# Edge lists loaded in pieces, edge tables built first, ten normalised tiles moved into the keys loop

## The chip, the cores and the metric

The kernel runs on one core of a Trainium2 chip, with TensorE (PE), VectorE (DVE), ScalarE (ACT), GpSimd (POOL), SyncE (SP) and 16 DMA engines. The metric is the device time of one execution in microseconds: the median of the runs.

## The reference

Two layers over 3125 nodes with 256 features and 53125 edges (sorted by destination, self loops among them). With x the stream and LN a normalisation of each row:

```python
xn = layernorm(x)
x = x + relu(segment_sum(edge_weight[:, None] * xn[src], dst) @ W0 + b0)   # messages
      + rms(linear_attention(rms(xn)) @ w_out + b_out) + xn                # mixer
x = x + moe(layernorm(x))            # 8 experts, 2 chosen, 256 wide, gelu
xn = layernorm(x)
x = x + xn @ w1.T + segment_sum((xn @ w3.T + b3)[src], dst) @ w2.T         # second messages
      + linear_no_attn(xn) + mlp(layernorm(...))
x = x + slice_attention(layernorm(x))
```

The change touches only the preparation for the first line: the normalisation of the rows, the tables of the edges, and the keys and queries of the first mixer.

## The kernel before

**Tiles.** The nodes are 25 tiles of 125 rows (TK = 125, T = 25). Rows are loaded and stored in 5 blocks of 5 tiles (NB, BT); a block is moved by two DMAs, rows 0 to 112 and 112 to 125. `X` holds the stream, `XN` its normalised tiles. The edges are 416 chunks of 128, five chunks to a group, so 84 groups; 83 of them are full.

**Edge tables.** The three lists dst, src and edge_weight are laid out with one group per partition (640 numbers each), in the buffers `e_i` and `e_f`, which are views of `KQ`. SP loads each list with one DMA of 83 partitions and one for the rest of 5 numbers (L551). Before this, DVE fills partitions 64 to 84 (L1499 to L1501), since the last group is padded, and SP waits for the last of these three fills. DVE's `indices()` makes each edge's place within a window of 96 nodes of its group, PE turns the lists to chunk form (15 transposes), and DVE's `tables()` copies them out as `src_i`, `dst_r` and `w_e`. `x_cnt` counts edges that fit no window; there are none to do with these inputs.

**Statistics.** For each block, DVE's `block_stats` waits for the block of x and takes mean and variance (L1652 to L1660), POOL raises to the power -1/2 (L654), and `block_bias` makes the shift (L1667). ACT's `normed(t)` (L1258) writes tile t of `XN`. SP stores each block of `XN` to the table in HBM once its five tiles are done (L567), and behind the last store issues the two loads of the experts' weights, 2 MB each.

**Keys loop.** `k_step` runs 27 steps on PE, ACT and DVE: step s takes tile s (transposes, and ACT's copy at L1249), tile s - 1 (the product with `Wg` on PE, DVE's maximum L1710 and shift L1714, ACT's copy L1277 and exponential L1279) and tile s - 2 (sum and scaling on DVE, transposes on PE, ACT's copy into `KQ`). Each engine runs its own part in program order. At the steps of `K_GROUPS`, PE also sums one group of messages: DVE has made the five one-hot matrices (L1538), POOL has gathered the five chunks of rows from the table (L663), PE multiplies (20 matmuls) and DVE adds the result to `HT` (L1552). POOL starts to gather when all ten stores of the table have landed, and has a ring of 24 chunks.

**After it.** One phase each follows for the attention's context and its folding, with two groups and one group in them; then the mixture of experts, 25 tiles of 8 slots, where the other groups are spread over the slots (`M_CUM`, which depends on the number of groups before it and not on their steps). POOL keeps three groups ahead. Layer 1 is built in the same way from a second table. A phase ends with a semaphore that all its engines raise.

The order of the work on every engine is written out by hand; no planner orders it.

Of the kernel before, what the change touches and what calls it, by code (L numbers as in the profile page):

```python
# [17 lines left out]
EC = 128  # L18
# [26 lines left out]
    return min(NG, -int(-(TK * (t + 1) + BACK) // STEP))  # L45


K_GROUPS = (10, 14, 18, 22, 26)
CTX_GROUPS = (1, 4)
FOLD_GROUPS = 1  # L50
G0 = len(K_GROUPS) + len(CTX_GROUPS) + FOLD_GROUPS
# [48 lines left out]
def build(nc, x, src, dst, edge_weight, W0g, b0g, wqkv, mem_kv, wout0, bout0, gout0, gpre, router, we1, be1,  # L100
# [15 lines left out]
    with ExitStack() as ctx:  # L116
# [323 lines left out]
        def half(t, n=T):  # L440

            return (t // 2, t % 2) if 0 <= t < n else None
# [102 lines left out]
        @block.sync  # L545
        def _(sp):
            for s in t_st:
                sp.sem_inc(s.s, s.credit)

            def load(o, i, s):  # L550
                sp.dma_start(o, i).then_inc(s.s, 16)  # L551

            sp.wait_ge(*s_pad.done(1))
            at = FULL * GK * EC
            for o, v in ((e_i[:, 1], dst), (e_i[:, 0], src), (e_f[:, 2], edge_weight)):
                load(o[0:FULL], v[0:at].rearrange("(g k e) -> g k e", k=GK, e=EC), s_idx)
                load(o[FULL:NG, 0, 0:REST], v[at:E].rearrange("(a e) -> a e", a=1), s_idx)
            xr = x.rearrange("(b t p) d -> b p t d", b=NB, p=TK)
            for b in range(NB):
                for lo, hi in ((0, 112), (112, TK)):  # L560
                    load(X[lo:hi, b * BT:(b + 1) * BT, :], xr[b, lo:hi], s_x[b])

            tr_ = table[0].rearrange("(b t p) d -> b p t d", b=NB, p=TK)
            for b in range(NB):
                sp.wait_ge(*a_xs.done(BT * (b + 1)))
                for lo, hi in ((0, 112), (112, TK)):
                    sp.dma_start(tr_[b, lo:hi], XN[lo:hi, b * BT:(b + 1) * BT, :]).then_inc(a_st.s, 16)  # L567
            load(w1, we1.rearrange("e (c p) n -> p e c n", p=128), s_w12)
            load(w2, we2.rearrange("e (c p) n -> p e c n", p=128), s_w12)

            sp.wait_ge(*ended(1))
            load(W0, W0g.rearrange("(c p) n -> p c n", p=128), s_w0)
            for o, i in ((r_g1, g1w1), (r_g2, g1w2), (r_g3, g1w3), (r_x, Wx), (r_o, Wo)):
                load(o, i.rearrange("(c p) n -> p c n", p=128), s_w)
            for o, i in zip(r_q32, (Wq, Wk, Wv)):
                for a in range(4):
                    load(o[32 * a:32 * a + 32, :], i, s_w)
            load(r_b, every(ln1b, 128), s_w)

            def store_t(j, u):  # L580

                sp.wait_ge(*t_pr.done(2 * j + u + 1))
                sp.dma_start(table[1][cols(2 * j + u), :], t_prb[u]).then_inc(t_st[u].s, 16)
            tiles(sp, store_t)


            sp.wait_ge(*ended(3))
            load(l_rawb.rearrange("p (c n) -> p c n", c=NHID), Wm1.rearrange("(c p) n -> p c n", p=128), l_raw)
            load(l_bb, every(ln2b, 128), l_row)
            for i, v in enumerate((bo, bm2)):  # L590
                load(rows[:, i, :], every(v, TK), l_row)
            load(f_wx[:, :, :], Wsx.rearrange("(c p) n -> p c n", p=128), f_w)
            for a in range(2):
                load(f_raw[64 * a:64 * a + 64, :], Wsl, f_w)
            load(f_temp, every(temp.rearrange("a h b c -> (a h b c)"), 128), f_w)
            load(f_bsl, every(bsl, TK), f_w)

            sp.wait_ge(*l_ev.done(NHID))
            sp.wait_ge(*l_b.done(NHID))
            load(l_rawb.rearrange("p (c n) -> p c n", c=C), Wm2.rearrange("(c p) n -> p c n", p=128), l_raw)  # L600


            sp.wait_ge(*ended(7))
            load(g_wfx, Wfx.rearrange("(c p) n -> p c n", p=128), g_w)
            load(g_wout, Wout.rearrange("(c p) n -> p c n", p=128), g_w)
            for i, v in enumerate((Wsq, Wsk, Wsv)):
                for a in range(2):
                    load(g_raw[64 * a:64 * a + 64, i, :], v, g_w)
            load(g_bfx, row(bfx), g_w)
            load(rows[:, 0, :], every(bout, TK), g_w)  # L610

            def store_h(j, u):

                sp.wait_ge(*h_ob.done(2 * j + u + 1))
                sp.dma_start(out[cols(2 * j + u), :], h_obb[u]).then_inc(h_st[u].s, 16)
            tiles(sp, store_h)

            sp.wait_ge(*h_st[0].done(T // 2 + 1))
            sp.wait_ge(*h_st[1].done(T // 2))
# [608 lines left out]
        def _(act):  # L1228
# [29 lines left out]
                nc.scalar.activation(XN[0:TK, t, :], tile(X, t), ACT.Identity, scale=LN[:, 0, one(t)],  # L1258
                                     bias=NMR[:, one(t)]).then_inc(a_xs.s, 1)

            for t in range(T):
                normed(t)
            act.wait_ge(*s_tab.done(3))
            act.wait_ge(*x_n.done(1))
# [1 line left out]
            def k_step(s, a, b, c):  # L1266
                if a:
                    t, u = 2 * a[0] + a[1], a[1]
                    act.wait_ge(*k_T.done(t + 1))

                    act.wait_ge(*k_L.free(t))
                    copy(a_xTb[u], blocks(u, 128, TK)).then_inc(k_yT.s, 1)
                if b:
                    t, u = 2 * b[0] + b[1], b[1]

                    act.wait_ge(*k_sub.done(t + 1))
                    nc.scalar.activation(k_kb[u], bank(2 + u, TK, 128, 128), ACT.Copy, scale=LN[:, 1, one(t)])\  # L1277
                        .then_inc(k_k.s, 1)
                    nc.scalar.activation(k_qb[u], k_qb[u], ACT.Exp, scale=LN[:, 1, one(t)]).then_inc(k_exp.s, 1)  # L1279
                if c:  # L1280
                    t, u = 2 * c[0] + c[1], c[1]
                    act.wait_ge(*k_KT.done(t + 1))
                    copy(KQ[:, 0:2, cols(t)], blocks(4 + u, 128, TK)).then_inc(k_KQ.s, 1)
            for s in range(T + 2):
                k_step(s, half(s), half(s - 1), half(s - 2))
            act.drain().then_inc(phase, 1)
            act.wait_ge(*ended(0))
# [207 lines left out]
        def _(dve):  # L1495
            v = nc.vector
            for s in (x_off, x_acc, c_er[0], k_sub, m_x, m_acc, q_lg, e_h, e_x, f_x, f_lg, h_ob):
                dve.sem_inc(s.s, s.credit)
            v.memset(e_i[64:NG, 0], 0)  # L1499
            v.memset(e_f[64:NG, 2], 0.0)  # L1500
            v.memset(e_i[64:NG, 1], -1).then_inc(s_pad.s, 1)  # L1501
            v.memset(rt[:, :, :], -1.0)

            once = Steps(dve, dve_steps, 0, passed)
# [93 lines left out]
            once.done(v.tensor_copy(x_low[:, :], x_lowi[:, :]))  # L1598
            def indices():

                dve.wait_ge(*s_idx.done(6))
                v.tensor_copy(e_f[:, 0:2], e_i).then_inc(s_rel.s, 1)
                dve.wait_ge(*s_rel.done(1))

                d, d0 = e_f[:, 1], x_low[:, :]
                once.done(v.tensor_tensor(d0, d0, e_f[:, 1, 0, 0:1], ALU.max))
                v.tensor_scalar(small[0:NG, 56:57], d0, FAR, None, ALU.add)
                once.done(v.tensor_scalar(e_rel, d, d0, None, ALU.subtract))  # L1610
                once.done(v.tensor_scalar(e_bad, e_rel, 0.0, None, ALU.is_lt))
                once.done(v.scalar_tensor_tensor(out=e_bad, in0=e_rel, scalar=float(W), in1=e_bad, op0=ALU.is_ge,
                                                 op1=ALU.max))
                v.scalar_tensor_tensor(out=d, in0=e_bad, scalar=small[0:NG, 56:57], in1=e_rel, op0=ALU.mult, op1=ALU.add)\
                    .then_inc(s_rel.s, 1)
                v.tensor_reduce(x_left[:, :], e_bad.rearrange("g k e -> g (k e)"), AX, ALU.add).then_inc(x_n.s, 1)
# [29 lines left out]
            def block_stats(b):  # L1646

                blk = slice(b * BT, (b + 1) * BT)
                plainly(s_x[b].done(1))
                sa.tile(b)  # L1650
                for i in range(BT):
                    sa.issued(v.bn_stats(bs[:, i, :], tile(X, b * BT + i)))  # L1652
                sa.settle(plain=True)
                for i in range(BT):
                    sa.issued(v.bn_aggr(MV[:, b * BT + i, :], bs[:, i, :]))
                sa.settle()
                sa.done(v.tensor_scalar(LN[:, 0, blk], MV[:, blk, 1], EPS, None, ALU.add))
                sa.done(v.reciprocal(LN[:, 1, blk], LN[:, 0, blk]))
                sa.done(v.tensor_tensor(LN[:, 1, blk], LN[:, 1, blk], MV[:, blk, 1], ALU.mult))
                v.tensor_scalar(LN[:, 1, blk], LN[:, 1, blk], float(D), 1e-24, ALU.mult, ALU.max).then_inc(a_var.s, 1)  # L1660
                sa.end()
# [6 lines left out]
                                       op0=ALU.mult, op1=ALU.mult).then_inc(a_nm.s, 1)  # L1668

            for b in range(NB):  # L1670
                block_stats(b)
                if b == 0:
                    indices()
                if b:
                    block_bias(b - 1)
                if b == 1:
                    tables()
                if b == 2:
                    vectors()
            block_bias(NB - 1)  # L1680
            v.tensor_scalar(RP1[:, :], LN[:, 0, :], 1.0, None, ALU.add).then_inc(a_r1.s, 1)
# [446 lines left out]
```

## Time and profile before

| | us |
|---|---|
| median of 3 runs | 1599.66 (1599.17 to 1599.88) |
| the profiled execution | 1598.13 |
| its span, first to last instruction | 1596.2 |
| PE busy | 1415.1 (89%) |
| DVE busy | 893.6 (56%) |
| ACT busy | 538.7 (34%) |
| POOL busy | 925.2 (58%) |
| mean granted TensorE clock | 0.967 of full speed |

Busy times are of the profiled execution. A profile divides it into 40 slices, lists each engine's instructions in order of time, with the idle time before them and what ended it, and gives the share of the 16 DMA engines that was busy in any stretch.

### The profile page before, as it was taken

To read this page: it belongs to the slowest core of one execution; us is meant where nothing else is said; L and a number is where in the kernel's file an instruction comes from. 1 tells how busy PE (TensorE), PEld (TensorE's weight loads), DVE (VectorE), ACT (ScalarE), POOL (GpSimd) and SP (SyncE) were. 2 spreads that over 40 slices of the span, in tenths; PEclk is the share of its full clock that TensorE was granted. 3 is DMA by queue.
4 is the path that set the end of the run, shared out by engine and by line. 5 is a ranking of instruction groups with operands and counts; after the bars stand their busy time and mean duration, and the time that the engine had idled before them with its cause. 6 is when DMAs were issued, how large, how long until landed. Compare 5 with 4: busy or idle time off the path is not lost. (4 is left out here: it accounts for less than half of the span.)

```text
span 1596.2 us, 26875 instructions
## 1 busy us (share of the span) xinstructions
PE 1415.1 (89%) x9242; PEld 1233.4 (77%) x9242; DVE 893.6 (56%) x2993; ACT 538.7 (34%) x1463; POOL 925.2 (58%) x1006
## 2 busy tenths in 40 slices
PE   0387799999999999999958979789999999999579
PEld 0266689999999999989845668588888888888357
DVE  0674466666666666666528864246555666556412
ACT  0452234434343443334414321013434334434210
POOL 1374476666667566765116657567777767676030
PEclk9999899999999999999989999699999999999869
DMA  3642332333233232322004323223332323232102
GB/s 90 181 151 67 97 90 80 94 89 94 77 90 90 87 89 77 104 77 82 8 10 131 109 80 106 80 83 90 87 89 84 95 78 90 87 89 82 32 7 74
DMA packets 64885, 135.52 MB, mean 85 GB/s; under 512 B 15996, under 2 KB 37108, under 8 KB 64750
## 3 DMA queue, kind: packets, MB, share of 16 engines
q0 software_dynamic: 39936, 109.11, 23.6%
q1 hardware_dynamic: 23612, 23.74, 4.9%
q8 instruction: 75, 1.23, 0.3%
q10 hardware_dynamic: 1202, 0.95, 0.2%
q14 instruction: 60, 0.49, 0.1%
HBM read 124.14 MB, written 9.60 MB: 84 GB/s over the span
## 5 line engine op out<-in xcount | busy, mean ns | idle before, releaser
L663 POOL DMA_INDIRECT big<-table,src_i x416 | 409.9, 985 | 181.0 <-issue 91.7
L663 POOL DMA_INDIRECT KQ<-table,src_i x416 | 397.1, 955 | 139.8 <-issue 109.4
L757 PE MATMUL pb<-stg,big 128*128 128x125 f32 x2400 | 314.5, 278 | 0.5 <-ACT stg L1249 0.5
L757 PEld LDWEIGHTS pb<-stg,big 128*128 128x128 f32 x2400 | 292.1, 193 | 6.4 <-issue 1.0
L1359 ACT ACTIVATE stg<-pb,vT 128x125 f32<-128x125 f32 x400 | 123.9, 362 | 284.0 <-PE pb L757 283.6
L757 PEld LDWEIGHTS pb<-onehot,big 128*128 128x128 f32 x1664 | 201.7, 194 | 16.8 <-DMA big<-table,src_i 7.5
L757 PE MATMUL pb<-onehot,big 128*128 128x96 f32 x1664 | 204.7, 277 | 6.1 <-DMA big<-table,src_i 5.4
L757 PEld LDWEIGHTS pb<-onehot,KQ 128*128 128x128 f32 x1664 | 198.3, 192 | 14.7 <-issue 11.3
L757 PE MATMUL pb<-big,stg 128*125 128x256 f32 x800 | 205.9, 380 | 0.4 <-ACT stg L1359 0.4
L757 PE MATMUL pb<-onehot,KQ 128*128 128x96 f32 x1664 | 198.1, 274 | 1.2 <-issue 0.6
L1885 DVE SCALAR_TENSOR_TENSOR X<-pb,rt,X 125x256 f32<-125x256 f32 x200 | 96.5, 483 | 166.3 <-PE pb L757 163.5
L757 PEld LDWEIGHTS pb<-big,stg 128*125 128x125 f32 x800 | 136.6, 188 | 13.6 <-ACT stg L1359 0.8
L1538 DVE TENSOR_SCALAR onehot<-iota,dst_r,w_e 128x96 f32<-128x96 f32 x416 | 110.9, 341 | 2.2 <-issue 1.3
L757 PE MATMUL pb<-WA,fsx 128*125 128x512 f32 x200 | 97.2, 610 | 1.4 <-ACT fsx L1249 1.4
L757 PE MATMUL pb<-big 128*125 128x256 f32 (+2 forms) x416 | 96.6, 383 | 0.0
L1552 DVE TENSOR_TENSOR HT<-HT,pb 128x192 f32 x168 | 58.4, 348 | 55.4 <-PE pb L757 54.7
L757 PEld LDWEIGHTS pb<-big 128*125 128x125 f32 (+1 forms) x416 | 77.3, 193 | 11.3 <-issue 0.9
L1541 DVE TENSOR_SCALAR onehot<-iota,dst_r 128x96 f32<-128x96 f32 x416 | 84.6, 279 | 0.3 <-issue 0.2
L761 PE MATMUL pb<-ident,stg 125*128 125x125 f32 (+3 forms) x264 | 53.1, 287 | 28.7 <-DVE stg L1522 9.7
L1441 ACT ACTIVATE big<-pb,small 128x125 f32<-128x125 f32 x200 | 59.5, 363 | 41.4 <-PE pb L757 41.1
L761 PEld LDWEIGHTS pb<-ident,stg 125*128 125x128 f32 (+3 forms) x264 | 36.4, 164 | 47.1 <-DVE stg L1522 19.0
L649 POOL TENSOR_TENSOR st<-st,neghalf 125x1 f32<-125x1 f32 x75 | 42.6, 573 | 47.8 <-DVE st L1517 46.7
(284 smaller groups left out, 1858.9 us busy)
## 6 DMA issues: line engine op xcount, KB each, us to landing
KQ<-table,src_i POOLq DMA_INDIRECT x416, 2.8
big<-table,src_i POOLq DMA_INDIRECT x416, 2.8
big<-in_L_ffn_w_dram SPq DMA_DIRECT2D x2, 2048.0 KB, 13.2
table<-tq SPq DMA_DIRECT2D x25, 125.0 KB
out_dram<-stg SPq DMA_DIRECT2D x25, 125.0 KB
X<-in_x_dram SPq DMA_DIRECT2D x5, 560.0 KB
table<-XN SPq DMA_DIRECT2D x5, 560.0 KB
stg<-in_L_mix_W_dram SPq DMA_DIRECT2D x2, 1024.0 KB, 5.2
```

Of the source, the lines that this page charges most:

```text
L649: nc.gpsimd.tensor_tensor(st_[:, 8:9], st_[:, 7:8], neghalf[:, 0:1], ALU.pow).then_inc(out.s, 1)
L663: nc.gpsimd.indirect_dma_start(out=rings[layer][i], out_offset=None, in_=table[layer], in_offset=bass.IndirectOffsetOnAxis(ap=src_i[:, c:c ...
L757: return pe.matmul(o, l, r, start=start, stop=stop, skip_group_check=True)
L761: return pe.transpose(o, i, ident[0:k, 0:k])
L1359: ins = nc.scalar.activation(m_gb[e % 2][:, a, :], bank(e % 2, 128, TK, a * TK), ACT.Gelu, bias=vT[:, b:b + 1])
L1441: ins = nc.scalar.activation(e_gb[:, a, :], bank(2 + (a // 2) % 2, 128, TK, (a % 2) * TK), ACT.Gelu, bias=bm[:, a:a + 1])
L1538: ins = v.tensor_scalar(onehot[:, g % 2, k, :], iota[:, :], dst_r[:, one(c)], w_e[:, one(c)], ALU.is_equal, ALU.mult)
L1541: ins = v.tensor_scalar(onehot[:, g % 2, k, :], iota[:, :], dst_r[:, one(c)], None, ALU.is_equal)
L1552: v.tensor_tensor(o, o, i, ALU.add)\
L1885: v.scalar_tensor_tensor(out=Xt, in0=bank(2 + e % 2, TK, D), scalar=rt[:, u, e:e + 1], in1=Xt, op0=ALU.mult, op1=ALU.add).then_inc(m_acc.s, 1)
```

## The change

SP loads each list in three pieces, of partitions 0 to 64, 64 to 80 and 80 to 83, and its rest. The first piece of dst waits for nothing; the second piece of each list waits for that list's own fill, and the fills are put in the order of the loads. On DVE, `indices()` runs ahead of block 0's statistics, `tables()` behind block 0 and `vectors()` (scales of the weights) behind block 1. ACT normalises 15 tiles ahead of the keys loop and the other ten, two by two, at the head of its steps 0 to 4. The five groups of the keys loop stand at steps 13, 16, 19, 22 and 25 and not at 10, 14, 18, 22 and 26.

```diff
-K_GROUPS = (10, 14, 18, 22, 26)
+K_GROUPS = (13, 16, 19, 22, 25)
+K_LEAD = 15
...
-            sp.wait_ge(*s_pad.done(1))
             at = FULL * GK * EC
-            for o, v in ((e_i[:, 1], dst), (e_i[:, 0], src), (e_f[:, 2], edge_weight)):
-                load(o[0:FULL], v[0:at].rearrange("(g k e) -> g k e", k=GK, e=EC), s_idx)
+            for i, (o, v) in enumerate(((e_i[:, 1], dst), (e_i[:, 0], src), (e_f[:, 2], edge_weight))):
+                vg = v[0:at].rearrange("(g k e) -> g k e", k=GK, e=EC)
+                for lo, hi in ((0, 64), (64, 80), (80, FULL)):
+                    if lo == 64:
+                        sp.wait_ge(*s_pad.done(i + 1))
+                    load(o[lo:hi], vg[lo:hi], s_idx)
                 load(o[FULL:NG, 0, 0:REST], v[at:E].rearrange("(a e) -> a e", a=1), s_idx)
...
-            for t in range(T):
+            for t in range(K_LEAD):
                 normed(t)
...
             for s in range(T + 2):
+                for t in range(K_LEAD + 2 * s, min(K_LEAD + 2 * s + 2, T)):
+                    normed(t)
                 k_step(s, half(s), half(s - 1), half(s - 2))
...
-            v.memset(e_i[64:NG, 0], 0)
-            v.memset(e_f[64:NG, 2], 0.0)
             v.memset(e_i[64:NG, 1], -1).then_inc(s_pad.s, 1)
+            v.memset(e_i[64:NG, 0], 0).then_inc(s_pad.s, 1)
+            v.memset(e_f[64:NG, 2], 0.0).then_inc(s_pad.s, 1)
...
-                dve.wait_ge(*s_idx.done(6))
+                dve.wait_ge(*s_idx.done(12))
...
             for b in range(NB):
+                if b == 0:
+                    indices()
                 block_stats(b)
                 if b == 0:
-                    indices()
+                    tables()
                 if b:
                     block_bias(b - 1)
                 if b == 1:
-                    tables()
-                if b == 2:
                     vectors()
```

## Rows read from the trace of the kernel before

**Rows 1.** The page's 40 slices of the span, busy tenths of PE
```profile
PE   0387799999999999999958979789999999999579
```
**Rows 2.** Order of time, DVE, start; columns start, us, instruction, idle before
```profile
2.10 0.59 DVE L1499 MEMSET KQ<- 20x640 int32 x1 [2.10 <-issue]
...
3.45 0.59 DVE L1501 MEMSET KQ<- 20x640 int32 x1
...
40.10 1.73 DVE L1652 BATCH_NORM_STATS2 bs<-X 125x6 f32<-125x256 f32 x5 [35.47 <-DMA X<-in_x_dram]
...
43.17 0.82 DVE L1602 CAST KQ<-KQ 84x1280 f32<-84x1280 int32 x1
...
47.77 1.72 DVE L1652 BATCH_NORM_STATS2 bs<-X 125x6 f32<-125x256 f32 x5
...
63.14 0.16 DVE L1667 SCALAR_TENSOR_TENSOR NMR<-MV,LN 125x5 f32<-125x5 f32 x1
...
65.30 0.17 DVE L1667 SCALAR_TENSOR_TENSOR NMR<-MV,LN 125x5 f32<-125x5 f32 x1 [2.00 <-POOL LN L654]
```
**Rows 3.** Order of time, ACT, last tiles and first steps of the keys loop
```profile
63.33 5.02 ACT L1258 ACTIVATE XN<-X,NMR,LN 125x256 f32<-125x256 f32 x10 [0.56 <-DVE NMR L1667]
68.26 0.35 ACT L1249 ACTIVATE stg<-pb 128x250 f32<-128x250 f32 x1
71.19 0.38 ACT L1249 ACTIVATE stg<-pb 128x250 f32<-128x250 f32 x1 [2.58 <-PE pb L761]
...
73.78 0.38 ACT L1249 ACTIVATE stg<-pb 128x250 f32<-128x250 f32 x1 [1.67 <-PE pb L761]
...
75.59 0.38 ACT L1249 ACTIVATE stg<-pb 128x250 f32<-128x250 f32 x1 [0.45 <-PE pb L761]
76.29 0.37 ACT L1277 ACTIVATE stg<-pb,LN 125x128 f32<-125x128 f32 x1 [0.32 <-DVE stg L1714]
...
77.41 0.38 ACT L1249 ACTIVATE stg<-pb 128x250 f32<-128x250 f32 x1 [0.19 <-PE pb L761]
78.36 0.37 ACT L1277 ACTIVATE stg<-pb,LN 125x128 f32<-125x128 f32 x1 [0.57 <-DVE stg L1714]
```
**Rows 4.** Order of time, PE: list transposes, first and last group of the loop
```profile
47.36 2.30 PE L761 MATMUL pb<-ident,KQ 84*128 84x84 f32 x15
...
91.41 2.47 PE L757 MATMUL pb<-onehot,KQ 128*128 128x96 f32 x20 [0.56 <-DVE onehot L1538]
...
127.54 2.38 PE L757 MATMUL pb<-onehot,KQ 128*128 128x96 f32 x20
```
**Rows 5.** Order of time, SP's DMA issues of the start
```profile
4.07 0.99 SPq L551 DMA_DIRECT2D KQ<-in_dst_dram  x2
5.11 0.28 SPq L551 DMA_DIRECT2D KQ<-in_src_dram  x1
5.44 10.96 SPq L551 DMA_DIRECT2D KQ<-in_src_dram  x1
...
22.82 18.75 SPq L551 DMA_DIRECT2D X<-in_x_dram  x10
```
**Rows 6.** Stretches: length, busy PE PEld DVE ACT POOL, clock, DMA share, GB/s
```profile
12.00:26.00 14.00, 0.00 (x0) 0.00 (x0) 0.00 (x0) 1.28 (x1) 0.00 (x0) 1.00 0.07 26
...
28.20:29.20 1.00, 0.00 (x0) 0.00 (x0) 0.00 (x0) 0.00 (x0) 0.00 (x0) 1.00 1.09 332
```
**Rows 7.** DMA issues: KB and us from issue to landing
```profile
KQ<-in_L_gnn_W_dram SPq DMA_DIRECT2D x1, 256.0 KB, 2.6
```
**Rows 8.** The table's tile view, 50 to 80 us: ns, first and last start
```profile
L663 POOL DMA_INDIRECT KQ<-table,src_i x5: 946/948/1161, 74.5 to 79.7; - x5
...
DMA to landing us min/median/max: 5.9/5.9/6.0
```
**Rows 9.** Stretches, as in group 6: the mixture, and layer 1
```profile
175.60:820.80 645.20, 637.74 (x4484) 578.95 (x4483) 393.79 (x1398) 250.83 (x662) 393.61 (x437) 1.00 0.27 79
820.80:1596.20 775.40, 691.34 (x4286) 584.97 (x4284) 418.62 (x1279) 234.91 (x660) 461.23 (x493) 0.94 0.28 81
```

## The prediction

> **What bounds the kernel now.** I read the page first, and in it the slices of TensorE (PE) [rows 1]. Each slice is 40 us. The first has PE at 0, the next three at 3, 8 and 7, and from there to the end it is nearly always 9. So what the change can reach is the start: whatever is taken off the time before PE's long busy part comes off the total, if nothing behind it stands at a fixed time.
>
> Next the order of time of that start, engine by engine. VectorE (DVE) has its longest wait there, 35.47 us, and it ends with the landing of x's first block. From 40.10 (the statistics of block 0) it works without a gap until the fifth block's are done, and its last shift of the means (L1667) starts at 65.30, after 2.00 us of waiting for POOL's power [rows 2]. ACT then finishes its 25 normalised tiles at 63.33 + 5.02 = 68.35 and at once makes the first copy of the keys loop, which the trace has at 68.26 [rows 3]. PE's first group stands at 91.41 [rows 4]. The chain is therefore: x lands, DVE's chain, ACT's normalised tiles, keys loop, context, mixture.
>
> Why x lands so late is seen in the transfers. SP issues the lists of dst, src and weights from 4.07; the second half of src takes until 16.40, and the first load of x is issued at 22.82 [rows 5]. From 12 to 26 us the DMA share is 0.07 at 26 GB/s, while one microsecond of an x load of 112 rows shows 1.09 and 332 GB/s [rows 6]. One sixteenth is 0.0625: the lists of 83 partitions run on one of the 16 DMA engines. Three lists of 207.5 KB at 26 GB/s are 24 us on that engine, and x's share of it is behind them.
>
> **The lists in pieces.** 64, 16 and 3 partitions. No row shows a load of 64 or of 3 partitions; the nearest are 112 (all engines) and 83 (one). I take it that 64 and 16 spread as 112 does, and keep the other end as a rival. By the Trainium skill, page "DMA: Bandwidth & Descriptors", section "Why a DMA increments its semaphore by 16 and not by 1", a load runs on as many engines as the largest number up to 16 that divides the sizes of its slowest dimensions on both sides: 16, 16 and 3 for the pieces, 1 for 83. The rows agree for 83; by it the sum is the one I make here.
>
> Spread out, 0.64 MB at 332 GB/s is 2 us, so the issues count. There are 12 where there were 6. The first one (64 partitions of dst) no longer waits. The next wait ends with the first memset of DVE, 2.10 + 0.59 = 2.69, where before it ended with the third, 3.45 + 0.59 = 4.04 [rows 2]; the other two memsets end at 3.4 and 4.0, ahead of the issues that wait for them. The three undisturbed issues in [rows 5] (the two of dst, and the first of src ahead of 5.44) take some 0.45 each with their gap: (5.11 - 4.07) / 2 = 0.52 at most. Eleven by 0.45 from 2.7 is 7.6. From issue to landing a 256 KB load took 2.6 [rows 7]; for the last piece, far smaller, I take 2.2. The lists are there at 9.8, with 8.5 and 12.6 as ends (0.35 each and 2.0; 0.52 each, 2.6 and 1.6 for the loads of ACT's queue that run beside).
>
> x's loads are issued from about 8. Block 0 is first needed when the index work is done, at 9.8 + (47.77 - 43.17) = 14.4 [rows 2]. That is over 6 us for 0.64 MB, of which the engines move the large part in about 2. Each later block is wanted over 3 us after the one before it. So I cost x's landing at nothing; what hides it is DVE's index work. If x's block 0 came at 17, the end would move by 2.6.
>
> **DVE's order.** indices() goes ahead of block 0's statistics, tables() from behind block 1 to behind block 0, vectors() from behind block 2 to behind block 1. Nothing is added, so the chain from the first of these instructions to the start at 65.30 stays 25.2 us long. It started at 40.10 and now starts at 9.8: the last shift starts at 35.0, the fourth block's (63.14 before) at 32.8. Gain 30.3. The table transposes on PE took 2.30 us, from 47.36 [rows 4], and now have block 0's 3.1 us of statistics (40.10 to 43.17) to hide in.
>
> **ACT's tiles in the loop.** Before the loop stand 15 tiles, and the first step takes two more (15 and 16), which need only the fourth block's shift. One costs 5.02 / 10 = 0.50 [rows 3]. From 32.8 they end at 33.9, where the first copy comes: 68.26 - 33.9 = 34.3 earlier, 4.0 more than the chain alone gives. The other eight stand in steps 1 to 4, 1.0 us in each, ahead of the copy of that step. In step 1 and step 2 they fall into idle time (ACT waited 1.67 before the copy at 73.78, and 2.58 before that in the step before). In step 3 ACT had 0.45 before the copy and 0.32 before L1277: 0.25 is left over. In step 4 it had 0.19 and 0.57: 0.25 again [rows 3]. Sum +0.5. Nobody else waits for these tiles inside those steps: PE wants tile 15 only at step 15. Bounds: 0 and +2.0 (all of steps 3 and 4).
>
> **The gathers.** The last store of the table now waits for tile 24, in step 4. Its copy was at 77.41; with shift 34.3 and the delays the tile ends at 44.0. Before, it ended at 68.35, and POOL's first gather stood at 74.5, 6.2 later [rows 3, 8]. Now 50.2: the gathers come 24.3 earlier and not 34. The first five took 5.9 to 6.0 to land and are spaced by (79.7 - 74.5) / 4 = 1.3 [rows 8], beside the 4 MB of expert weights that SP issues behind the stores: the fifth is there at 50.2 + 5.2 + 6.0 = 61.4. The new list of groups puts group 0 at step 13: 91.41 - 34.3 + 0.5 + three plain steps of 2.07 (the copies at 75.59 and 77.41 are 1.8 apart in the fast start; from there L1277 repeats every 2.07, 76.29 to 78.36) = 63.8. So the group finds its rows, with 2.4 to spare, and that cover is thin. After it five gathers take 6.3 us and three steps with a group some 7.0. I cost this at 0; end +4.
>
> **The groups' places.** In the old list four groups lie between 91.41 and 127.54: 36.1 us for 16 steps, which at 2.07 would be 33.1, so a group costs 0.75 inside the loop [rows 4]. Now the fifth is inside it too (step 25 and not 26): +0.75, less about 0.5 at the tail, where DVE's one-hots held the last maximum. Take +0.3, ends -0.3 and +1.
>
> **The sum.** -30.3 - 4.0 + 0.5 + 0 + 0.3 = -33.5 at the end of the keys loop. Context, fold and mixture are started by the phase before them, the weights for the experts landed long before, and POOL's 55 gathers ahead of the mixture need 55 by 1.3, 72 us, from 50.2, while the mixture begins near 139, so in both kernels they are issued by then. The rest is the same work. The profiled execution took 1598.13 (span 1596.2 and 1.9 around it); the median is 1599.66, 1.5 above it. 1598.1 - 33.5 = 1564.6 for such an execution, and 1566 for the median.
>
> **Rivals.**
> - *Landings late.* ACT's queue moves its own megabyte in the same microseconds, so the lists land at 12.6, or x's block 0 at 17. The overlap speaks for it, the full share of [rows 6] against. +3: 1569.
> - *The gathers are the wait that takes the place of the old one.* Group 0 waits for its rows if they take 12 us to land instead of 6: 6 - 2.4 = +3.6, 1570. For it: 10 of the 34 us aren't given to the gathers.
> - *The pieces don't spread.* Then 24 us of one engine remain, lengthened by ACT's rows; lists at 36, index work till 40.6, and the chain's start gains 4, the tiles 4, less 0.8: 1592.
> - *Small loads pay one after another.* At 2.6 each, eleven from 2.7 land at 31: 21 later than I say, 1587. Against it: SP issued src at 5.11, while dst was still moving. The Trainium skill's page "DMA: Bandwidth & Descriptors", section "Anatomy of one DMA", gives a fixed part of about 2 us per DMA and its section "Bandwidth" advises large transfers; paid in series by that figure the estimate would be some 22 us, and 1578.
> - *Slower: the mixture loses its clock.* From 175.6 to 820.8 the granted clock was 1.00 (2.4 GHz), with PE busy for 637.7 of 645.2; in the rest it was 0.94, so the half level (1.2 GHz) does occur under such load [rows 9]. If the shifted start brought it into the mixture, each us at half level costs 0.5: from 67 us on the gain is gone, and at 80 the time is 1606. Against it: the mixture does the same work in the same order, and had none of it.
>
> **How the numbers follow.** Forecast 0.74, late landings 0.08, gathers 0.09, no spread 0.03, in series 0.02, lost clock 0.02, anything else 0.02. The likeliest time is 1566. Low 1560: landings at 8.5, no cost in loop and groups (-1.3 - 0.5 - 0.6), and 3.5 for half-clock time that falls elsewhere (span mean 0.967). High 1575: both small rivals at once (+6.6) and the loop's ends. About 0.2% (3.2 us) is what a measurement can tell from no change: faster 0.96, same 0.01, slower 0.03.
>
> **What would show it.** Right: a high DMA share before 12 us and none of one sixteenth; x issued near 8; DVE's first cast near 10 and its last shift near 35; ACT's first copy of the loop near 34; the first gather near 50; PE's group 0 near 64 with no wait on a gather; the page's later slices as before. Wrong: a share of 0.06 after 12 us, DVE idle between index work and block 0, PE waiting for a gather at step 13, or another granted clock in the mixture.

## The result and the profile after

The changed kernel takes 1574.14 us (median of 4 runs, 1569.09 to 1574.84), the kernel before 1599.77 beside it: 0.9835 of the time, 95% interval 0.982 to 0.985, so 25.6 us less where 33.5 were forecast. The profiled execution took 1574.84, with a span of 1573.1, a mean clock of 0.963 and PE busy for 1419.0 (90%). It is the slowest of the changed kernel's four, while the profiled one of the kernel before (1598.13) is faster than any of the four that 1599.77 is the median of.

The slices of the page: PE starts a slice earlier, and from the third slice on it is much the old picture. The DMA line shows what became of the start: 6 tenths in the first slice, where the kernel before had 3.

```profile
PE   1887999999999999999959988789999999999578
DMA  6632322333233323321033223232332323232102
```

SP's issues in order of time. The twelve pieces are issued by 7.43, near the 7.6 of the forecast. x's ten loads are issued from 7.47 (the forecast said 8), but take 13.78 us, where ten by 0.45 would be 4.5: SP is held back.

```profile
0.93 2.88 SPq L552 DMA_DIRECT2D KQ<-in_dst_dram  x4
3.86 1.79 SPq L552 DMA_DIRECT2D KQ<-in_src_dram  x4
5.70 1.73 SPq L552 DMA_DIRECT2D KQ<-in_edge_weight_dram  x4
7.47 13.78 SPq L552 DMA_DIRECT2D X<-in_x_dram  x10
```

DVE in order of time answers to [rows 2]. Two waits, in brackets, matter: the index work starts when the last list lands, at 11.47 (forecast 9.8), and block 0's statistics start at 19.39 after 3.23 us of waiting for x, where the forecast had no wait. The last shift starts at 40.09 and not at 35.0.

```profile
11.47 0.82 DVE L1608 CAST KQ<-KQ 84x1280 f32<-84x1280 int32 x1 [6.82 <-DMA KQ<-in_edge_weight_dram]
...
15.35 0.81 DVE L1622 TENSOR_REDUCE x_left<-KQ 84x1 f32<-84x640 f32 x1
19.39 1.73 DVE L1658 BATCH_NORM_STATS2 bs<-X 125x6 f32<-125x256 f32 x5 [3.23 <-DMA X<-in_x_dram]
...
37.93 0.16 DVE L1673 SCALAR_TENSOR_TENSOR NMR<-MV,LN 125x5 f32<-125x5 f32 x1
40.09 0.17 DVE L1673 SCALAR_TENSOR_TENSOR NMR<-MV,LN 125x5 f32<-125x5 f32 x1 [2.00 <-POOL LN L658]
```

ACT in order of time answers to [rows 3]. Two tiles (1.09) stand ahead of the first copy and of each of the next four. The first copy is at 39.21, 0.88 ahead of the last shift; before it was 2.96 behind it.

```profile
38.21 1.09 ACT L1262 ACTIVATE XN<-X,NMR,LN 125x256 f32<-125x256 f32 x2 [0.65 <-DVE NMR L1673]
39.21 0.36 ACT L1253 ACTIVATE stg<-pb 128x250 f32<-128x250 f32 x1
39.47 1.08 ACT L1262 ACTIVATE XN<-X,NMR,LN 125x256 f32<-125x256 f32 x2
42.14 0.38 ACT L1253 ACTIVATE stg<-pb 128x250 f32<-128x250 f32 x1 [1.59 <-PE pb L765]
...
48.39 1.08 ACT L1262 ACTIVATE XN<-X,NMR,LN 125x256 f32<-125x256 f32 x2
49.37 0.37 ACT L1253 ACTIVATE stg<-pb 128x250 f32<-128x250 f32 x1
```

PE's first two groups, which answer to [rows 4]: no wait for a gather, only for DVE's one-hots. POOL's first gather is at 55.56, 6.1 behind the last tile, as before.

```profile
68.62 2.47 PE L761 MATMUL pb<-onehot,KQ 128*128 128x96 f32 x20 [0.24 <-DVE onehot L1544]
...
76.54 2.37 PE L761 MATMUL pb<-onehot,KQ 128*128 128x96 f32 x20
```

The mixture starts with ACT's first tile of the stream: at 172.70 before (first fence) and at 143.63 after (second), 29.1 us earlier. I use this mark in all that follows.

```profile
172.70 0.60 ACT L1343 ACTIVATE X<-X,NMR,RP 125x256 f32<-125x256 f32 x1 [8.73 <-DVEq L1791]
```

```profile
143.63 0.60 ACT L1349 ACTIVATE X<-X,NMR,RP 125x256 f32<-125x256 f32 x1 [8.88 <-DVEq L1797]
```

The spans differ by 23.1 only. From that mark to the end the kernel before took 1596.2 - 172.70 = 1423.5 and the changed one 1429.5, with the same instructions. Stretches of the changed kernel, to be held against [rows 9]: the mixture has the full clock again, and the turn of the layers behind it has half of it for 23.9 us.

```profile
148.40:790.10 641.70, 635.70 (x4472) 577.52 (x4470) 392.42 (x1393) 250.37 (x659) 394.20 (x437) 1.00 0.28 80
790.10:814.00 23.90, 10.04 (x15) 3.84 (x16) 2.48 (x9) 1.89 (x4) 10.15 (x6) 0.50 0.22 67
```

The same stretch of the kernel before had 0.64:

```profile
820.80:844.70 23.90, 9.94 (x18) 3.52 (x16) 3.81 (x12) 2.84 (x5) 11.77 (x8) 0.64 0.30 90
```

PE is busy for only 10 us of it, so that difference is small: from PE's first product there to the next group of messages it is 35.0 us before (819.42 to 854.43) and 35.7 after (790.16 to 825.88).

And the last stage, where DVE adds a tile and SP stores it. From PE's first product in it to the end of the span it takes 46.9 us before (from 1549.27) and 50.9 after (from 1522.25). Before, a tile came every 1.73 us (1591.07 to 1592.80) and DVE waited for PE; after, every 2.10 us (1566.56 to 1568.66), and it waited for the store of the tile two back. First before, then after:

```profile
1591.07 0.42 DVE L2094 TENSOR_TENSOR stg<-X,pb 125x256 f32<-125x256 f32 x1 [1.30 <-PE pb L757]
1592.80 0.42 DVE L2094 TENSOR_TENSOR stg<-X,pb 125x256 f32<-125x256 f32 x1 [1.30 <-PE pb L757]
```

```profile
1566.56 0.42 DVE L2100 TENSOR_TENSOR stg<-X,pb 125x256 f32<-125x256 f32 x1 [1.62 <-DMA out_dram<-stg]
1568.66 0.42 DVE L2100 TENSOR_TENSOR stg<-X,pb 125x256 f32<-125x256 f32 x1 [1.69 <-DMA out_dram<-stg]
```

### The profile page after: what moved, and what is told of

Read it like the earlier page. It is cut to its first block and busy times, and to the rows that moved or that the text cites. A ratio compares the mean times of both kernels' runs of the same rounds, so it can differ in the third digit from the quotient of the medians.

```text
span 1573.1 us, 26882 instructions
## 1 busy us (share of the span) xinstructions
PE 1419.0 (90%) x9242; PEld 1235.9 (79%) x9242; DVE 894.4 (57%) x2993; ACT 539.3 (34%) x1463; POOL 926.5 (59%) x1006
## 5 line engine op out<-in xcount | busy, mean ns | idle before, releaser
L761 PEld LDWEIGHTS pb<-onehot,KQ 128*128 128x128 f32 x1664 | 197.9, 192 | 14.4 <-issue 11.3
```

The lines of the kernel that those rows point to most:

```text
L761: return pe.matmul(o, l, r, start=start, stop=stop, skip_group_check=True)
```

## The experiments

Eleven runs, one of them the changed kernel again. They were made on three chips: the first four runs on one, the next four (from "The changed kernel again" to the late start) on the second, the three with four buffers on the third. All comparisons with the kernel before are made on the same chip as the run.

**The pieces alone.** Before, with SP's loads, the fills' order and the count of 12:

```diff
+                for lo, hi in ((0, 64), (64, 80), (80, FULL)):
+                    if lo == 64:
+                        sp.wait_ge(*s_pad.done(i + 1))
+                    load(o[lo:hi], vg[lo:hi], s_idx)
```

> Before, with only the lists loaded in pieces (and the three fills in the new order). If the one engine that carried the lists was the cause of x's late landing, the first statistics start when x's block 0 lands, near 18 to 19.5 us where the full change had 19.39 and before had 40.10, and all the rest moves with it: ACT's first copy of the keys loop near 68.3 - 21 = 47.5, time 1578 to 1581. Rival (the pieces alone do not speed x; the new order on DVE and ACT does most): under 8 us of gain, 1592 or more.

1577.74 us (1576.02 to 1579.08), ratio 0.9854 (0.9838 to 0.9871). DVE in order of time:

```profile
19.21 1.73 DVE L1655 BATCH_NORM_STATS2 bs<-X 125x6 f32<-125x256 f32 x5 [14.56 <-DMA X<-in_x_dram]
...
44.40 0.17 DVE L1670 SCALAR_TENSOR_TENSOR NMR<-MV,LN 125x5 f32<-125x5 f32 x1 [2.00 <-POOL LN L657]
```

x's block 0 is there at 19.21, the first copy of the loop at 47.36 and the mixture at 151.32: 21.4 of the 29.1 us. That the lists went in one piece each was the cause; that such a piece runs on one engine rests on the share of 0.07 [rows 6]. Block 0 lands at 19.2 here and at 19.4 in the full change, so there the index work (4.6 us) falls into time in which DVE would wait for x anyway: 44.40 against 40.09, which is all the new order gives.

**All but the pieces.** The full change, each list in one load of 83 partitions:

```diff
-                for lo, hi in ((0, 64), (64, 80), (80, FULL)):
-                    if lo == 64:
-                        sp.wait_ge(*s_pad.done(i + 1))
-                    load(o[lo:hi], vg[lo:hi], s_idx)
+                sp.wait_ge(*s_pad.done(i + 1))
+                load(o[0:FULL], vg, s_idx)
...
-                dve.wait_ge(*s_idx.done(12))
+                dve.wait_ge(*s_idx.done(6))
```

> The full change, but each list is loaded by one DMA of 83 partitions again. If the pieces are what brings the gain, the lists land at 36 to 38 us (0.64 MB on one engine, share 0.07), the index work starts there, ACT's first copy is near 38 + 28 = 66 and the time is 1594 to 1598. If the order on DVE and ACT were enough, x's blocks would be used earlier and the time would be below 1588.

1595.05 us (1593.73 to 1599.97), ratio 0.9958 (0.9944 to 0.9972).

```profile
37.14 0.82 DVE L1606 CAST KQ<-KQ 84x1280 f32<-84x1280 int32 x1 [32.50 <-DMA KQ<-in_edge_weight_dram]
```

The lists land at 37.1, as expected, and from 12 to 26 us the DMA share is 0.07 again. My first copy, "near 66", was a miss: it came at 61.54, since I had added the chain and forgotten that the tiles give 3.8 here as well. The mixture starts at 168.62, 4.1 earlier than before. Without the pieces the rest is worth some 4 to 6 us: 4.1 at the mark, where a first group at half clock (4.58 us long and not 2.47) had cost some 2, and 6.4 between the medians.

**All 25 tiles ahead of the loop.**

```diff
-K_LEAD = 15
+K_LEAD = 25
```

> The full change with all 25 tiles normalised ahead of the keys loop. By my sum the ten tiles in the loop are worth 4.0 less 0.5: the first copy of the loop then stands at 40.09 + 0.2 + 2.8 = 43.1 and not 39.2, the loop's end 3 to 4 us later, time +3 to +4 (1576 to 1579 against the 1574 of the full change), and the gathers start about 1 us earlier. Rival: the loop is bound by the gathers or by ACT, and the move is worth under 1 us.

1575.65 us (1574.73 to 1577.93), ratio 0.9837 (0.982 to 0.9853): by the time it can't be told from the full change. The profile can tell it: the last shift is at 40.66 and the first copy at 43.62, 2.96 behind it, where the full change has it 0.88 ahead. That is 3.84 us for the ten tiles, the 4.0 of the sum. The mixture starts at 149.59, 6.0 later, of which 0.6 is a later landing and the rest beyond 3.84 is a stretch at half clock on the first group, of which more below. The end took most of it back: 1426.6 us from the mark, 2.9 less than the profile of the full change. One part of my expectation was a miss: the first gather came at 49.91, 5.7 us earlier than in the full change and not 1.

**The old steps for the groups.**

```diff
-K_GROUPS = (13, 16, 19, 22, 25)
+K_GROUPS = (10, 14, 18, 22, 26)
```

> The full change with the groups of the keys loop at the old steps 10, 14, 18, 22, 26. In the full change the first gather was at 55.6 and took 6.1 to 6.7 to land, and group 0 ran at 68.6. At step 10 PE would want it near 62.4; the fifth chunk lands near 55.6 + 5.2 + 6.7 = 67.5. If the new places are what hides the gathers, PE waits about 5 us in front of group 0 and the time is 3 to 5 us over the full change. Rival: the loop's later steps take the wait back (ring full, gathers ahead) and nothing is lost: within 1 us.

1576.32 us (1573.35 to 1577.72), ratio 0.9842 (0.9823 to 0.986). Again the intervals overlap, and the profile decides. PE, first group:

```profile
61.81 1.30 PE L761 MATMUL pb<-onehot,KQ 128*128 128x96 f32 x8 [1.01 <-DMA KQ<-table,src_i]
63.64 2.06 PE L761 MATMUL pb<-onehot,KQ 128*128 128x96 f32 x8 [0.53 <-DMA KQ<-table,src_i]
65.92 1.17 PE L761 MATMUL pb<-onehot,KQ 128*128 128x96 f32 x4 [0.22 <-DMA KQ<-table,src_i]
```

PE waits for gathered rows three times, 1.8 us in sum, and the group takes from 61.81 to 67.09, 2.8 us longer than the 2.47 of the full change; the matmuls from 63.6 on are at half clock, which is some 2 of the 2.8. The mixture starts at 147.03, 3.4 later though the first copy was 0.9 earlier. So the new steps do cover the gathers. At the old ones the wait proper costs about 1.8, less than the 5 I had said. Whether the half clock came with the waits isn't shown; other runs had it on the first group without any wait for rows.

**The changed kernel again**, as the mark on the second chip.

> The changed kernel once more, unaltered, as the mark for the runs beside it. Index work at 10.3 to 11.5, block 0's statistics at 18.5 to 20, first copy of the keys loop at 38 to 40, mixture's start near 143.6. What comes after the mixture's start was 1423.0 to 1429.6 us long in the six profiles so far, whatever the kernel: here it will be one of these two ends too, by the stores of the output (20.3 or 21.6 for the last 95 matmuls, 4 or 6.5 behind them) and by half-clock time at the turn of the layers. Time 1569 to 1576.

1577.74 us (1573.69 to 1578.73), ratio 0.9864 (0.985 to 0.9879). Index work at 10.73, block 0 at 18.77 after 3.35 of waiting, first copy at 38.59, mixture at 144.53. From the mark to the end 1427.3: so the two ends that I named are no two ends, and lengths between them occur. The median also lies above the 1569 to 1576 that I had given.

**ACT's loads moved.** Five of ACT's 17 loads of the start are issued behind its fifth tile:

```diff
-            load(wo0, wout0)
-            for i, v in enumerate((b0g, bout0, gout0)):
-                load(rows[:, i, :], every(v, TK))
-            act.wait_ge(*s_const.done(2))
-            load(b2row[0:NE, :], be2)
...
             for t in range(K_LEAD):
                 normed(t)
+                if t == BT - 1:
+                    act.dma_start(wo0, wout0).then_inc(s_row.s, 16)
+                    for i, r in enumerate((b0g, bout0, gout0)):
+                        act.dma_start(rows[:, i, :], every(r, TK)).then_inc(s_row.s, 16)
+                    act.wait_ge(*s_const.done(2))
+                    act.dma_start(b2row[0:NE, :], be2).then_inc(s_row.s, 16)
```

DVE's scale of one of these rows goes to the end of its chain, behind a wait for all five.

> The changed kernel, but ACT issues five of its loads (the first output weight, the three rows that go to 125 partitions each, the experts' biases; 0.5 MB) only behind its fifth normalised tile. Theory: these loads hold the few engines they run on while x's block 0 waits there, since block 0 landed at 19.4 though all engines together had moved more than two blocks by then. Then block 0's statistics start at 15 to 16 without idle time, the chain ends 3.2 us earlier, the lists may also land 1 to 2 earlier: mixture's start at 139 to 140.5, time 3 to 5 under the changed kernel. Rival: x's own loads are slow in this order (1.1 of share with 220 to 240 GB/s, 75 ns a packet): nothing moves by more than 1 us.

1566.67 us (1565.27 to 1569.12), ratio 0.9798 (0.9784 to 0.9812), against 0.9864 for the changed kernel beside it.

```profile
10.07 0.82 DVE L1611 CAST KQ<-KQ 84x1280 f32<-84x1280 int32 x1 [5.42 <-DMA KQ<-in_edge_weight_dram]
14.67 1.72 DVE L1660 BATCH_NORM_STATS2 bs<-X 125x6 f32<-125x256 f32 x5
```

Block 0 has no wait in front of it, the lists are there at 10.07, and the mixture starts at 139.53, 5.0 before the run beside it. The medians are 11.1 apart, far more than the 3 to 5 I had given. If the marks of the other executions lie as in the profiles, some 6 of these are behind the mark; the profiles show 2.8 there (1427.3 and 1424.5), and the rest isn't explained by this experiment.

From 12 to 20 us the DMA engines as a whole were no faster for it. The first line is the changed kernel, the second this one:

```profile
12.00:20.00 8.00, 3.38 (x22) 2.80 (x22) 4.59 (x10) 0.00 (x0) 0.00 (x0) 1.00 1.11 231
```

```profile
12.00:20.00 8.00, 3.38 (x22) 2.80 (x22) 7.65 (x25) 0.00 (x0) 1.98 (x1) 1.00 1.12 239
```

Share and rate are nearly the same there. The difference is in the 4 us before, from 8 to 12. The DMA view has a line for each queue, with packets, MB and share of the 16 engines; q1 carries SP's loads and q10 ACT's. The changed kernel:

```profile
q10 hardware_dynamic: 450, 0.38, 34.1%
q1 hardware_dynamic: 363, 0.41, 33.5%
```

This run:

```profile
q1 hardware_dynamic: 828, 0.84, 89.0%
q10 hardware_dynamic: 107, 0.00, 1.5%
```

With ACT's loads in flight, both queues together kept two thirds of the engines' time busy, though SP had x's loads queued; without them SP's queue alone moved twice as much, and SP's ten issues of x took 8.68 us and not 13.78. So it is whose packets stand in front of block 0's. That they stand on a few of the engines fits the third left idle, but is argued, not shown; no view here splits the share by engine. Nor is it shown which of the five loads did it, since they were moved together. By the Trainium skill, page "DMA: Bandwidth & Descriptors", section "Why a DMA increments its semaphore by 16 and not by 1", rows of 125 partitions would run on 5 engines.

**Block 0 first.** As that run, with block 0's two loads ahead of the lists and DVE's old order:

```diff
+            load_x(0)
             at = FULL * GK * EC
...
-                if b == 0:
-                    indices()
                 block_stats(b)
                 if b == 0:
-                    tables()
+                    indices()
                 if b:
                     block_bias(b - 1)
                 if b == 1:
+                    tables()
+                if b == 2:
                     vectors()
```

> As the run with ACT's five loads moved, and in addition SP loads block 0 of x ahead of the lists, and DVE has before's order again (statistics of block 0, index work, block 1, tables). Theory: block 0 lands at 4 to 6 us, its statistics are made while the lists are on their way, index work from 9 to 11; the chain's last shift then starts at 31 to 34 where the changed kernel has 40.09: mixture's start 135 to 138, time 6 to 9 under the changed kernel. Rival: the lists are pushed back by as much as block 0 is brought forward, and it is no better than the run with the five loads moved.

1565.92 us (1564.17 to 1568.85), ratio 0.9792 (0.9778 to 0.9806): not to be told from the run before it.

```profile
6.49 1.73 DVE L1664 BATCH_NORM_STATS2 bs<-X 125x6 f32<-125x256 f32 x5 [1.85 <-DMA X<-in_x_dram]
...
11.60 0.83 DVE L1615 CAST KQ<-KQ 84x1280 f32<-84x1280 int32 x1 [1.95 <-DMA KQ<-in_edge_weight_dram]
```

The lists come 1.5 later, at 11.60, while block 0 saves 3.07 of the chain: the first copy is at 32.67 against 34.28. Most of the 1.6 us is lost again behind the first group, which takes 4.58 in place of 2.47 at half clock; the mixture starts at 139.26, later than the 135 to 138 I had given. Both theories were half right.

**A late start.** DVE fills a buffer 12 times before anything else:

```diff
+            for i in range(12):
+                v.memset(stg[:, :], 0.0).then_inc(s_go.s, 1)
+                dve.wait_ge(*s_go.done(i + 1))
```

> The changed kernel behind 12 fills of a buffer on DVE that all other engines wait for, some 29 us. If half-clock time and the slow stores hang on the clock time at which a stage comes, the part behind the mixture's start has before's length (1423.5) and the sum is 1597 to 1598 at best. Rival: they scatter from run to run and have nothing to do with the shift: the time is the changed kernel's plus the delay, and the part behind the mixture's start takes both lengths in different runs.

1608.60 us (1605.61 to 1612.63), ratio 1.0054 (1.004 to 1.0067). The delay was 34.2 (index work at 44.97 against 10.73), a fill took 2.79 with its wait. From the mark (179.68) to the end it took 1431.2, the longest of all, though the mark lies within 7 us of before's. The median is 3.3 us under the changed kernel's plus the delay. So a stage's place in time isn't what makes the rest long or short, as far as this one distance shows.

**Four output buffers**, in the kernel before, in the changed one, and in the one with ACT's loads moved:

```diff
-        h_obb = [part(stg, 514 + 256 * u, [TK, D]) for u in range(2)]
+        h_obb = [part(stg, 514 + 256 * i, [TK, D]) for i in range(4)]
...
-                dve.wait_ge(*h_st[u].free(j))
+                if t > 3:
+                    dve.wait_ge(*h_st[t % 4].done(t // 4))
```

> The kernel before with four buffers for the output tiles of the last stage instead of two. The last 95 matmuls took 20.3 us in profiles where DVE hardly waited for a store and 21.6 to 23.8 where it did (14.6 to 24.7 us of waits). If the store's landing, longer in some executions, is what spreads the runs, all of these profiles show 20.3, and the runs lie within 2 us of each other instead of 5: median 1597 to 1598.5, lowest as before. Rival: the spread comes from half-clock time in the middle; then it stays at 4 to 6 us.

> The changed kernel with the same four buffers. With the output stage even in both, the difference to before with four buffers is what the start gives: 28.2 to 29.1 us at the mixture's start, less 0 to 2.5 for half-clock time at the turn of the layers: 26 to 29. Time 1568 to 1572. Rival: the change itself makes the last stage slower, and the difference stays at 23 to 25.

> The run with ACT's five loads moved behind the fifth tile, and four output buffers: mixture's start at 139.5, last stage 20.3, time 1562 to 1566, 4 to 5 under the changed kernel with four buffers. Rival: the buffers gain nothing where the stores land early, and it is equal to the run without them (1566.7).

| | median, range | ratio to before, interval |
|---|---|---|
| before, four buffers | 1599.12 (1597.89 to 1600.71) | 0.9991 (0.9981 to 1.0002) |
| changed, four buffers | 1569.59 (1568.22 to 1573.71) | 0.9806 (0.9785 to 0.9827) |
| ACT's loads moved, four buffers | 1563.85 (1562.89 to 1569.12) | 0.9767 (0.9749 to 0.9785) |

DVE's waits from 1530 us on, which are those of its last adds. First the changed kernel with two buffers, then with four; us in total, times, longest:

```profile
DVE stg L2100 <- PE pb L761: 15.6, 12, 1.7
DVE stg L2100 <- DMA out_dram<-stg: 14.6, 9, 1.7
```

```profile
DVE stg L2103 <- PE pb L763: 28.7, 22, 1.7
```

No wait for a store is left, and the last stage takes 46.9 to 47.4 us in all three profiles. From the mark to the end they took 1425.9, 1425.3 and 1425.6: 0.6 us apart, where the ten profiles with two buffers span 8 (1423.0 to 1431.2). That closeness is in part luck: the runs of the two changed kernels with four buffers are still spread over 5.5 and 6.2 us. The kernel before was spread over 8.6 us in 17 runs (1596.89 to 1605.53) and over 2.8 in 12 with four buffers. Its median fell by 1.7, to 1599.12, which is above the 1597 to 1598.5 that I had given, and the interval of that ratio reaches 1.

The difference of the medians with four buffers is 29.5 us, a little over what I gave (26 to 29). The two profiles give less: their marks are 26.4 apart (171.26 and 144.90) and their spans 27.0. The third kernel's mark came at 141.07, not 139.5; its first group was at half clock.

The rival, that the change slows the last stage, isn't settled by this. Four buffers take the waits for stores out of both kernels, whatever made them long. In the ten profiles with two buffers the last stage took 46.9 to 47.8 us in four (before, the pieces alone, ACT's loads moved, block 0 first), 50.7 to 51.0 in five (all tiles ahead, old steps, all but the pieces, and both profiles of the changed kernel) and 53.1 behind the late start. No kernel was profiled in both forms. The wide spread of the unaltered kernel before says that the slow form occurs there too; but against before the changed kernel gained 25.6 and 21.1 us with two buffers and 29.5 with four, so it seems to have met the slow form more often. Why is open.

## Why the prediction was right, and where it was off

- **What bounds the start, and that all of it comes off the total.** Right at the mark: the pieces alone give 21.4 of 29.1, without them 4 remain, and the mixture's stretch has its old shape. Of the 29.1 us, 25.6 came off the median.
- **SP's issues.** Eleven by 0.45 gave 7.6, and the last one ended at 7.43.
- **The lists land at 9.8.** The index work starts at 9.84 to 11.47 in six profiles with the pieces first, 11.47 being the one compared here, so 1.7 late but inside the bounds. In a seventh, the changed kernel with four buffers, it starts at 14.37, past my upper end of 12.6. I had counted ACT's loads only in the upper end.
- **x's landing costs nothing.** This is the step that failed. I gave block 0 6.4 us (8 to 14.4) for a load that the engines move in 2, from the share of one burst [rows 6], and no other queue's packets stood in that burst. In the changed start ACT's packets are in front of it, and DVE waits 3.23. Moving five of ACT's loads takes the whole wait away and brings the lists as well. The rival "landings late" named this cause and gave 3; with the 1.7 of the lists it is 5.1 of the chain (40.09 against 35.0).
- **ACT's tiles in the loop.** 4.0 forecast, 3.84 measured. Their cost inside the loop was +0.5: the copy of step 4 is at 10.16 behind the first, before at 9.15, but up to the first group it is made good: 68.62 - 39.21 = 29.41 against 91.41 - 68.26 + 6.21 = 29.36, with 6.21 for the three steps that the group stands later. So 0. I had priced ACT's delay as if it stayed on the path.
- **The gathers.** The first one came at 55.56, 5.4 behind the 50.2 of the forecast, as the whole chain did; no wait at the new steps, some at the old. Right with its thin cover.
- **The groups' places.** +0.3 forecast. From the first group to the mixture 75.0 us, and 81.3 - 6.2 = 75.1 before: 0. The same stretch took 79.7 in the kernel before with four buffers, the same instructions up to there, and 75.6 and 75.8 in two other profiles of the changed start; so the 0 has over 1 us of scatter in it, and with it the 29.1 of the mark.
- **The sum.** -33.5 became -29.1 at the mark: +5.1 for the landings, +0.2 for the tiles, -0.8 for loop and groups, give -29.0.
- **The rest is the same work.** True, but not the same time. In the two profiles it is 6.0 longer after the change: 3.9 in the last stage, from the output's stores (2.10 us a tile and not 1.73, and a later last landing), and 2 ahead of it, of which 0.7 at the turn of the layers with its half clock and the rest further on in layer 1. How much of the 3.9 is scatter and how much the change, the runs leave open. The profile of before has one of the shortest ends of all (1423.5), and I took its last stage as fixed. I had 3.5 us in the range for such things, on the low side only.
- **No spread, in series, lost clock in the mixture:** none came. Against "in series" stand the twelve pieces, issued by 7.43 and all landed by 11.47. The second estimate given there, 1578, leaves out the 2.7 at which the row of loads begins; with it, 22 us in series would have meant 1581.

The time lies inside the range, 8 us above the likeliest. Between the profiles' marks 4.4 of these are there, which is the landings less what I had added for the loop; the remainder is behind the mark, where the same kernel differs from one execution to another (1427.3 and 1429.5 in two profiles of the changed kernel, 1423.0 to 1431.2 in all ten).

A version with ACT's five loads moved and four output buffers beats both: 1563.85 us, 0.9767 of the kernel before.

## What to carry to other kernels

Look at the DMA share of a long wait for a load: 0.07 is one engine of sixteen, and loading 83 partitions as 64, 16 and 3 was worth 21 us here. When a transfer is brought forward, price it with the packets that the other queues have in flight at its new time, not with its own best burst; the loads that nobody needs yet belong behind it. And before a few us are put down to a change, compare the same stage in several executions: the last stage with its two store buffers took 46.9 to 53.1 us from profile to profile, and the whole gain of ACT's tiles in the loop is 3.8.

## What the runs showed of the hardware

- Pieces of 64, 16 and 3 partitions bring the lists 25.7 us earlier than whole ones of 83 (11.47 against 37.14), and each costs SP about 0.45 us to issue.
- Ten loads of x queued at once, in part with ACT's beside them, ran at 231 to 239 GB/s with a share of 1.11, where one burst in the kernel before had 332 with 1.09. Why the packets are slower side by side wasn't tried.
- The first group of the keys loop met half clock (1.2 GHz) in six of the eleven experiments and in neither of the two compared profiles. PE's stretch in the run with block 0 first:

```profile
61.70:68.50 6.80, 6.70 (x28) 6.22 (x29) 4.26 (x16) 1.32 (x4) 5.28 (x6) 0.50 0.41 118
```

It puts the second group 10.4 us behind the first in place of 7.9. In the changed kernel PE did the same instructions with the same gaps in the 7 us before its first group, and the clock stayed at 1.00. What decides it is open.
- The last stores of 125 KB take 2.85 to 3.63 us to land in the chain of waits of the changed kernel, 2.79 to 3.62 in its second profile, and 2.93 to 2.96 in that of the pieces alone. What makes them differ is open.
